# Mamba and local-attention blocks on eight cores: who splits a weight, in which form the decay sums run, and four reordered steps

## The chip, the cores and the metric

The kernel runs on the 8 cores of one Trainium2 chip. Every core runs the same program on its own half of one of four sequences, and no core talks to another. The metric is device time in microseconds (us) of the slowest core, as the median of several executions. Five engines of a core matter here. PE (TensorE) does matrix products and transposes, with the weight load shown apart as PEld. DVE (VectorE) and ACT (ScalarE) do elementwise work, POOL (GpSimd) does elementwise work more slowly, and SP (SyncE) issues DMAs. Each engine takes its own instructions strictly in order, and semaphores join the engines.

## The reference

The computed function is a sandwich of two residual blocks with layer norms. Cut to what matters:

```python
def _mamba_fwd(x, norm_scale, w_in, conv_weight, conv_bias, A_log, dt_bias, w_out):
    xn = x * rsqrt(mean(x * x, -1) + EPS) * norm_scale
    gate, ssm_in, dt_raw, B, C = split(xn @ w_in)                 # 512, 512, 8, 64, 64 columns
    h = silu(conv_bias + sum(conv_weight[k] * shifted(ssm_in, k) for k in range(4)))
    dt = softplus(dt_raw + dt_bias)
    A_bar = exp(-exp(A_log) * dt)                                 # per head, per token
    states[t] = A_bar[t] * states[t - 1] + B[t] * (dt[t] * h[t])
    y = (states @ C) * silu(gate)
    return x + y @ w_out

def _layer(x, wqkv, qs, ksc, wo, lg, lb, w1, b1, w2, b2):         # twice
    q, k, v = split(shift_token(x) @ wqkv)                        # 8 heads of 64
    q, k = rotary_xpos(l2norm(q) * qs, l2norm(k) * ksc)
    x = x + local_attention(q, k, v) @ wo                         # own and previous window of 128
    a, g = split(layernorm(shift_token(x)) * lg + lb) @ w1 + b1)
    return x + (a * gelu(g)) @ w2 + b2                            # 682 hidden columns

x = x + layernorm(mamba(layernorm(x)))
x = x + layernorm(two_layers(layernorm(x)))
```

All of it is float32. Products with projection weights keep float32 accuracy by splitting both sides into a high part, rounded to the faster type fp32r, and a low remainder: three fp32r products in place of one fp32 product. A name that ends in `_hi` or `_lo` is such a part.

## The kernel before

A core holds 8 tiles of 128 tokens. The mamba block works on 4 groups of 2 tiles (MG, MT). The attention and feed-forward layers work on tiles 3 to 7 (Q0 to TILES-1), the feed-forward part in two groups of 3 and 2 tiles (FGROUPS), each in 6 chunks of hidden columns (FC).

The order of the work is written out by hand, for each engine in a function of its own. In the mamba block a slot `s` (a function on each of the four engines, L572 on PE, L743 on ACT, L1020 on DVE, L1196 on POOL) joins three things. It takes tile `s + 1` into the state, gives the output of tile `s`, and does one half of the input projection of a later group (`half` 0 or 1). The steps that the change touches are these.

- `convolved` (L712, ACT): the SiLU of the four 128-column chunks of the convolution. Chunks 0 to 2 are convolved by DVE (`conv`, L930, three instructions of line L938 each), chunk 3 by PE (`convolve`, L505). Before, ACT takes chunk 3 last.
- `gate` (L517, PE): the gate projection of a tile, in every odd slot two of them. The second waits until all four SiLUs of the group are done (`m_silu`), since it overwrites the bank from which chunk 3 is read. `h_tokens` (L550) then transposes the convolved features, and DVE multiplies them by dt (`weighted`, xdt).
- `normed` (L453, PE): the transposes of the next group's normed input. For groups 2 and 3 it stands right behind `h_tokens`, led by three fillers (`keep_busy`, L448): products of constants that nobody reads.
- `decay_steps` (L1168, POOL) spreads dtA over a 128 x 1024 array, once from its high part and once from its low part (dAtri_hi, dAtri_lo). `decay_sums` (L541, PE) sums them with a triangular matrix in four fp32r products (L546, L547), and ACT takes the exponential (`decays`). DVE splits dtA at the end of `softplus_out`.
- `tail_statistics` and `tail_sum` (DVE): the layer norm of the mamba output; for tiles 2 and 3 both run at the end of slot 4.
- `ffn_weights_lo` (L1769, POOL): the low parts of the three feed-forward weight pieces, one per attention step. The third (w2, L1772) is in the last step, i = 7. SP waits for it before it loads the next layer's attention weights into the same buffer `stage` (`load_attention_weights`). ACT splits those in the first chunks of the feed-forward part (L1329) and DVE behind it (L1336).
- `residual` of the feed-forward part (DVE, L1987) adds a group's output to X. PE runs `project_v` of the next layer, the last `down`, and then, at the start of the next attention, `transpose_k` and `transpose_q`. DVE's answers to these are `keys_lo` and `queries_lo`, for which the first scores wait.

## Time and profile before

| | before |
|---|---|
| device time, median of 3 runs | 374.95 us (374.9 to 376.15) |
| the profiled execution: its own time | 375.61 us |
| its span on the slowest core (core 0) | 373.8 us |
| spans of the eight cores | 369.8 to 373.8 us |
| busy: PE, DVE, ACT, POOL | 328.6, 285.2, 226.7, 170.0 us |
| mean granted TensorE clock, core 0 | 0.954 of full speed |

The span runs from the first to the last instruction, and 1.8 us of the device time lie outside it. By time in the trace the mamba block fills some 0 to 130 us, the first layer's attention the time to 214 us and its feed-forward part that to 255 us, the second layer the rest. The granted clock takes two levels, 1.00 (2.4 GHz) and 0.50 (1.2 GHz).

### The profile page before, as it was taken

The numbers are of one execution on the slowest core, as the hardware profiler recorded it, in microseconds if no ns is written. First come the engines' busy times: TensorE is split into PE (matmuls) and PEld (weight loads), VectorE is DVE, ScalarE is ACT, GpSimd is POOL, SyncE is SP. The second block draws the span as 40 slices with busy tenths as digits, with TensorE's granted clock in tenths as the row PEclk, the third lists the DMA queues.
The fourth block names the chain that finished last, engine by engine and source line by source line (L and its number), as shares of the span: only waits on it lengthen the run. The fifth ranks groups of instructions, "written<-read, shape, count | busy, mean of one in ns | idle before, by whom it ended". The sixth has DMA issues, their size and how long they took to land.

```text
span 373.8 us, 6600 instructions; the slowest of 8 cores (369.8 to 373.8 us)
## 1 busy us (share of the span) xinstructions
PE 328.6 (88%) x2348; PEld 273.4 (73%) x2348; DVE 285.2 (76%) x815; ACT 226.7 (61%) x505; POOL 170.0 (45%) x159
## 2 busy tenths in 40 slices
PE   7877878989989998999994999996999999499991
PEld 4564756759867887778674999895787788499991
DVE  3664877888986877889888758885787977965675
ACT  0584956776563157788883865334888987563340
POOL 1203444715746685377966021135539676402022
PEclk9997999989999999999998799997899999789997
DMA  7900006000500000000000800060000000000001
GB/s 167 322 38 0 1 2 224 0 3 0 204 34 1 2 3 0 2 2 1 2 21 1 306 20 0 2 236 2 0 3 1 2 3 21 3 0 16 0 2 70
DMA packets 4902, 16.02 MB, mean 43 GB/s; under 512 B 646, under 2 KB 2054, under 8 KB 4358
## 3 DMA queue, kind: packets, MB, share of 16 engines
q1 hardware_dynamic: 4870, 15.60, 12.7%
q8 instruction: 19, 0.31, 0.3%
q14 instruction: 13, 0.11, 0.1%
HBM read 14.29 MB, written 0.66 MB: 40 GB/s over the span
## 4 chain that ended last, share of the span: by engine, by line
PE 41%; DVE 35%; ACT 9%; issue 7%; POOL 6%; POOLq 0%; DVEq 0%; ACTq 0%
PE psum L399 7%; DVE cacc L938 6%; PE psum L401 5%; PE psum L400 5%; DVE Pm L1637 5%; PE psum L451 5%; PE psum L1444 4%; POOL rnk L1745 3%; DVE ggT_lo L1984 2%; DVE gg L1978 2%; PE psum L1416 2%; ACT ggT_hi L1952 2%; PE psum L583 2%; POOL rk L1749 2%; PE psum L1426 2%
## 5 line engine op out<-in xcount | busy, mean ns | idle before, releaser
L1523 ACT ACTIVATE Pm<-Pm,nb,s8q 128x256 f32<-128x256 f32 x80 | 47.1, 590 | 16.6 <-DVE nb L1642 16.5
L1952 ACT ACTIVATE ggT_hi<-gg 128x384 fp32r<-128x384 f32 (+3 forms) x24 | 11.3, 472 | 31.5 <-DVE gg L1978 31.5
L938 DVE SCALAR_TENSOR_TENSOR cacc<-convx,msm,cacc 128x256 f32<-128x256 f32 x36 | 26.6, 741 | 3.9 <-ACT cacc L685 3.1
L1637 DVE CUSTOM_DVE_ANT_0 Pm<-psum,mask_sets 128x256 f32<-128x256 f32 x80 | 29.1, 420 | 0.0
L399 PE MATMUL psum<-hnT_hi,w_hi 128*128 128x384 f32 (+3 forms) x88 | 28.4, 323 | 0.3 <-DVE hnT_lo L1863 0.3
L1733 POOL TENSOR_TENSOR t<-t 128x512 f32<-128x512 f32 x10 | 12.9, 1295 | 34.6 <-DVE t L1354 34.6
L399 PE MATMUL psum<-wqkv_hi,hT_hi 128*128 128x512 f32 x64 | 27.8, 435 | 1.0 <-DVE hT_lo L1318 0.9
L400 PE MATMUL psum<-hnT_lo,w_hi 128*128 128x384 f32 (+3 forms) x88 | 27.2, 309 | 0.0
L401 PE MATMUL psum<-hnT_hi,w_lo 128*128 128x384 f32 (+3 forms) x88 | 27.1, 308 | 0.0
L401 PE MATMUL psum<-wqkv_hi,hT_lo 128*128 128x512 f32 x64 | 25.7, 401 | 0.0
L400 PE MATMUL psum<-wqkv_lo,hT_hi 128*128 128x512 f32 x64 | 25.7, 401 | 0.0
L1426 PE MATMUL psum<-squares_sb,Pm 128*128 128x128 f32 x160 | 22.8, 291 | 1.7 <-ACT Pm L1523 1.4
L451 PE MATMUL psum<-idle_data,ones 128*64 128x256 f32 x82 | 21.9, 425 | 2.5 <-DVE ones L1079 2.2
L1984 DVE TENSOR_TENSOR ggT_lo<-gg,ggT_hi 128x384 fp32r<-128x384 f32 (+3 forms) x24 | 13.9, 580 | 11.7 <-ACT ggT_hi L1952 11.7
L1426 PEld LDWEIGHTS psum<-squares_sb,Pm 128*128 128x128 f32 x160 | 19.7, 150 | 4.2 <-ACT Pm L1523 3.3
L399 PE MATMUL psum<-wo_hi,oT_hi 128*128 128x256 f32 x40 | 12.6, 315 | 10.1 <-DVE oT_lo L1664 10.1
L1444 PE MATMUL psum<-PT,V 128*64 128x128 f32 x320 | 21.4, 278 | 0.0
L1185 POOL TENSOR_TENSOR xw<-xdt,ecum 128x512 f32<-128x512 f32 x7 | 8.2, 1173 | 28.4 <-ACT etot L732 14.3
L399 PE MATMUL psum<-xnT_hi,win_hi 128*128 128x256 f32 x46 | 15.7, 341 | 4.8 <-DVE xnT_lo L928 2.8
L399 PE MATMUL psum<-w_hi,ggT_hi 128*128 128x256 f32 (+1 forms) x60 | 17.5, 291 | 2.6 <-DVE ggT_lo L1984 2.3
L451 PEld LDWEIGHTS psum<-idle_data,ones 128*64 128x64 f32 x82 | 12.1, 153 | 10.5 <-issue 3.1
L1444 PEld LDWEIGHTS psum<-PT,V 128*64 128x64 f32 x320 | 17.1, 136 | 3.0 <-issue 3.0
(248 smaller groups left out, 1137.0 us busy)
## 6 DMA issues: line engine op xcount, KB each, us to landing
stage<-wqkv SPq DMA_DIRECT2D x2, 1536.0 KB, 8.6
stage<-w SPq DMA_DIRECT2D x2, 1386.0 KB, 7.9
tab<-rot SPq DMA_DIRECT2D x2, 768.0 KB, 11.2
stage<-w SPq DMA_DIRECT2D x2, 768.0 KB, 9.4
stage<-w_in SPq DMA_DIRECT2D x2, 612.0 KB, 7.6
xin<-x_in SPq DMA_DIRECT2D x4, 256.0 KB, 10.4
stage<-wo SPq DMA_DIRECT2D x2, 512.0 KB, 9.4
stage<-w_out SPq DMA_DIRECT2D x1, 512.0 KB, 10.6
```

The source lines that it names most:

```text
L399: pe.matmul(dst, hi_w, hi_x, start=start, stop=False, skip_group_check=True)
L400: pe.matmul(dst, hi_w, lo_x, start=False, stop=False, skip_group_check=True)
L401: return pe.matmul(dst, lo_w, hi_x, start=False, stop=stop, skip_group_check=True)
L451: pe.matmul(psum[0:NS, bank, 0:2 * P], ones64[:], idle_data[:], start=True, stop=True, skip_group_check=True)
L938: ve.scalar_tensor_tensor(acc, convx[:, c, k:k + MW], convw[:, k, c:c + 1], acc, ALU.mult, ALU.add).then_inc(m_conv, 1)
L1426: last = pe.transpose(psum[:, 3 + 2 * g + j, at:at + P], Pm[:, 4 * g + 2 * j + a2, s, :], ident)
L1444: last = pe.matmul(psum[DH * j:DH * j + DH, 2, pair * P:(pair + 1) * P], V[:, tile % 3, head * DH:(head + 1) * DH], PT[:, 4 * g + 2 * j + ...
L1523: last = act.activation(Pm[:, at, :, :], Pm[:, at, :, :], ACT.Exp, bias=nb[:, head:head + 1], scale=s8q[:, head:head + 1], accum_out=rs[:, ...
L1637: last = ve.tensor_tensor_reduce(Pm[:, at].rearrange("p s k -> p (s k)"), psum[:, 3 + 2 * g + j, a2 * 2 * P:(a2 + 1) * 2 * P], mask, 1.0, ...
L1733: gp.tensor_tensor(t1[:, 1, :] if into is None else into[:], t1[:, 1, :], t2[:, 1, :], ALU.add).then_inc(a_ksum, 1)
L1952: act.activation(ggT_hi[0:w, c, 0:tokens(b)], gg[c % 2][0:w, 0:tokens(b)], ACT.Copy).then_inc(f_gghi, 1)
L1984: ve.tensor_tensor(ggT_lo[0:w, c, 0:tokens(b)], gg[c % 2][0:w, 0:tokens(b)], ggT_hi[0:w, c, 0:tokens(b)].bitcast(F32), ALU.subtract).then_ ...
```

## The change

It has five parts, each a few lines.

1. The decay sums use fp32. POOL makes one array dAtri per tile in place of two, PE makes two fp32 products in place of four fp32r ones, DVE no longer splits dtA (two small instructions per group less), and ACT no longer makes the rounded triangular matrix.
2. In even-half slots `decay_sums` comes ahead of the next group's transposes (`normed`), and the fillers there are gone.
3. ACT takes PE's chunk second in `convolved`, and the second `gate` waits for two SiLUs of the group in place of four.
4. DVE runs `tail_sum` for tiles 2 and 3 behind the next xdt, no longer at the end of slot 4.
5. DVE splits w2, in the last attention step ahead of its copy of the probabilities. At the border between the layers `transpose_k` comes ahead of the last `down`, and the last feed-forward residual comes behind `keys_lo`.

```diff
@@ mamba_tensor, normed
-                if g > 1:
-                    keep_busy(pe, 6, 3)
                 pe.wait_ge(m_xn, g + 1)
@@ gate
                 if t:
-                    pe.wait_ge(m_silu, CH * (g + 1))
+                    pe.wait_ge(m_silu, CH * g + 2)
@@ decay_sums
                 for i in range(2):
-                    pe.matmul(psum[:, 1 + i, :], tri_gt_r[:], dAtri_hi[:, 4 * i:4 * i + 4, :], start=True, stop=False)
-                    last = pe.matmul(psum[:, 1 + i, :], tri_gt_r[:], dAtri_lo[:, 4 * i:4 * i + 4, :], start=False, stop=True)
+                    last = pe.matmul(psum[:, 1 + i, :], tri_gt, dAtri[:, 4 * i:4 * i + 4, :], start=True, stop=True)
@@ slot (PE)
-                if half == 0 and g > 1:
-                    normed(g)
                 if half == 1:
                     conv_input(g, 2)
                 if NSTATE <= into < TILES:
                     decay_sums(into)
+                if half == 0 and g > 1:
+                    normed(g)
@@ convolved (ACT)
-                act.wait_ge(m_pconv, g + 1)
-                act.activation(hconv[b][:, CV, :], psum[:, 6 if g else 1, MW:2 * MW], ACT.Silu, ...)
+                    if c == 0:
+                        act.wait_ge(m_pconv, g + 1)
+                        act.activation(hconv[b][:, CV, :], psum[:, 6 if g else 1, MW:2 * MW], ACT.Silu, ...)
@@ softplus_out (DVE)
-                ve.tensor_copy(dtA_hi[b][:], dtA[b][:]).then_inc(m_dt_step, 1)
-                ve.tensor_tensor(dtA_lo[b][:], dtA[b][:], dtA_hi[b][:].bitcast(F32), ALU.subtract).then_inc(m_dtA, 1)
@@ slot (DVE)
                     tail_statistics(ve, 1)
-                    tail_sum(ve, 1)
@@ mamba_vector, behind the slots
             weighted(i, i // MT % 2, i % MT)
+            tail_sum(ve, 1)
             tail_x1_statistics(ve, 1)
@@ decay_steps (POOL)
-                for dst, part in ((dAtri_hi, dtA_hi), (dAtri_lo, dtA_lo)):
-                    last = gp.tensor_tensor(dst[:], ...)
+                gp.tensor_tensor(dAtri[:], tri_le..., dtA[b][:, t, :]..., ALU.mult).then_inc(m_dAtri, 1)
@@ attention_vector, step
                     attention_residual(ve, l, i - 1)
+                    ve.wait_ge(f_whi, 3 * l + 3)
+                    ve.wait_ge(f_wlo, 3 * l + 2)
+                    ve.tensor_tensor(w2_lo[:], w2_raw, w2_hi[:].bitcast(F32), ALU.subtract).then_inc(f_wlo, 1)
                     probs(i, 0)
@@ attention_vector, start of layer 1
                 keys_lo(ve, l, Q0)
+                group_residual(ve, l - 1, FG - 1)
                 queries_lo(ve, l, Q0)
@@ attention_gpsimd
-                if i > Q0 + 1:
+                if Q0 + 1 < i < TILES - 1:
                     ffn_weights_lo(i - Q0 - 2)
@@ ffn_tensor, group, and attention_tensor (where it is removed)
                     project_v(pe, l + 1, Q0)
+                    transpose_k(pe, l + 1, Q0)
                 down(G, b, FC - 1)
```

On PE in slot 1 (the end of the second gate, the transposes of tile 2, and what follows), before:

```order
L399 MATMUL psum<-win_hi,xnT_hi 128x512
L400 MATMUL psum<-win_lo,xnT_hi 128x512
L401 MATMUL psum<-win_hi,xnT_lo 128x512
L557 MATMUL psum<-squares_sb,hconv 128x128 x4
L451 MATMUL psum<-idle_data,ones 64x256 x3
L465 MATMUL psum<-squares_sb,xn 128x128 x4
L546 MATMUL psum<-dAtri_hi,tri_gt_r 128x512
L547 MATMUL psum<-dAtri_lo,tri_gt_r 128x512
L546 MATMUL psum<-dAtri_hi,tri_gt_r 128x512
L547 MATMUL psum<-dAtri_lo,tri_gt_r 128x512
```

and after:

```order
L394 MATMUL psum<-win_hi,xnT_hi 128x512
L395 MATMUL psum<-win_lo,xnT_hi 128x512
L396 MATMUL psum<-win_hi,xnT_lo 128x512
L549 MATMUL psum<-squares_sb,hconv 128x128 x4
L539 MATMUL psum<-dAtri,squares_sb 128x512 x2
L458 MATMUL psum<-squares_sb,xn 128x128 x4
```

The fillers have gone, and the decay products stand ahead of the transposes of xn.

On ACT in slot 2 (the SiLUs of group 2's convolution, with the split of attention weights among them, then gates and the normed input), before:

```order
L716 ACTIVATE hconv<-cacc,msm 128x256
L1329 ACTIVATE wqkv_hi<-stage 128x1536
L716 ACTIVATE hconv<-cacc,msm 128x256
L1329 ACTIVATE wqkv_hi<-stage 128x1536
L716 ACTIVATE hconv<-cacc,msm 128x256
L720 ACTIVATE hconv<-psum,msm 128x256
L1331 ACTIVATE wo_hi<-stage 128x1024
```

and after:

```order
L707 ACTIVATE hconv<-cacc,msm 128x256
L1314 ACTIVATE wqkv_hi<-stage 128x1536
L712 ACTIVATE hconv<-psum,msm 128x256
L707 ACTIVATE hconv<-cacc,msm 128x256
L1314 ACTIVATE wqkv_hi<-stage 128x1536
L707 ACTIVATE hconv<-cacc,msm 128x256
L1316 ACTIVATE wo_hi<-stage 128x1024
```

The chunk that comes from PSUM moved from the last place to the second.

On DVE in the last attention step (i = 7, each layer), before:

```order
L1837 TENSOR_SCALAR h_0<-h_0,fmv,frstd 128x128
L1624 TENSOR_TENSOR X<-X,psum 128x256
L1646 COPY PT<-psum 128x512
L1660 RECIPROCAL rinv<-rs 128x8
L1852 TENSOR_SCALAR hT<-psum,fsm 128x384 x2
```

and after:

```order
L1822 TENSOR_SCALAR h_0<-h_0,fmv,frstd 128x128
L1608 TENSOR_TENSOR X<-X,psum 128x256
L1669 TENSOR_TENSOR w_lo<-stage,w_hi 128x1536
L1630 COPY PT<-psum 128x512
L1644 RECIPROCAL rinv<-rs 128x8
L1837 TENSOR_SCALAR hT<-psum,fsm 128x384 x2
```

The low part of w2 stands between the residual and the first copy of transposed probabilities.

## Rows read from the trace of the kernel before

**Rows 1.** The page: engines on the chain that ended last.

```profile
PE 41%; DVE 35%; ACT 9%; issue 7%; POOL 6%; POOLq 0%; DVEq 0%; ACTq 0%
```

**Rows 2.** Chain in order of time: start us, duration us, instruction.

```profile
45.03 1.72 DVE cacc L938
46.77 2.01 DVE cacc L938
48.81 0.50 DVE cacc L938
...
55.01 0.23 PE psum L547
...
58.74 1.83 DVE dtu L949
...
69.44 2.01 DVE cacc L938
...
76.91 0.43 PE psum L400
```

**Rows 3.** Timeline of POOL: start, duration, line, instruction, idle before and releaser.

```profile
44.39 2.07 POOL L1175 TENSOR_TENSOR dAtri_hi<-squares_sb,dtA_hi 128x1024 fp32r<-128x1024 f32 x1
46.42 2.07 POOL L1175 TENSOR_TENSOR dAtri_lo<-squares_sb,dtA_lo 128x1024 fp32r<-128x1024 f32 x1
```

**Rows 4.** Timeline of PE, slots 0 to 3.

```profile
44.31 2.00 PE L513 MATMUL psum<-convx,tap_squares 128*128 128x256 f32 x8
...
50.35 0.47 PE L399 MATMUL psum<-win_hi,xnT_hi 128*128 128x512 f32 x1 [1.49 <-ACT hconv L720]
...
52.68 1.51 PE L451 MATMUL psum<-idle_data,ones 128*64 128x256 f32 x6 [0.25 <-ACT sgate L711]
...
76.30 0.62 PE L399 MATMUL psum<-win_hi,xnT_hi 128*128 128x512 f32 x1 [1.92 <-ACT hconv L720]
```

**Rows 5.** Stretches of 1 us: busy time, then granted clock (third number from the end).

```profile
77.00:78.00 1.00, 1.00 (x4) 0.71 (x4) 1.00 (x3) 0.58 (x2) 0.00 (x0) 0.50 0.06 16
...
258.00:259.00 1.00, 1.00 (x10) 1.00 (x12) 0.00 (x0) 0.36 (x2) 0.62 (x1) 0.50 0.00 0
```

**Rows 6.** Timeline of ACT, start of slot 1.

```profile
52.03 0.60 ACT L711 ACTIVATE sgate<-psum 128x512 f32<-128x512 f32 x1 [1.34 <-PE psum L401]
...
54.95 0.67 ACT L675 ACTIVATE xnT_hi<-psum 128x256 fp32r<-128x256 f32 x2
```

**Rows 7.** Timelines of POOL, DVE and PE in the first layer's last attention step.

```profile
200.77 3.42 POOL L1772 TENSOR_TENSOR w_lo<-stage,w_hi 128x1536 fp32r<-128x1536 f32 x1
...
201.90 2.31 DVE L1642 SCALAR_TENSOR_TENSOR nb<-mx,s8q 128x4 f32<-128x4 f32 x1
...
209.60 0.69 DVE L1646 COPY PT<-psum 128x512 f32<-128x512 f32 x1 [1.28 <-PE psum L1426]
...
204.96 0.55 PE L399 MATMUL psum<-wo_hi,oT_hi 128*128 128x256 f32 x1 [5.05 <-DVE oT_lo L1664]
```

**Rows 8.** Reload of `stage`: SP's issue, median us to landing, first readers on ACT and DVE.

```profile
204.22 0.34 SPq L429 DMA_DIRECT2D stage<-wqkv  x1
...
stage<-wo SPq DMA_DIRECT2D x1, 512.0 KB, 9.7
...
217.77 1.47 ACT L1329 ACTIVATE wqkv_hi<-stage 128x1536 fp32r<-128x1536 f32 x1
...
221.76 1.75 DVE L1336 TENSOR_TENSOR wqkv_lo<-stage,wqkv_hi 128x1536 fp32r<-128x1536 f32 x1
```

**Rows 9.** Timelines of POOL and DVE and the chain (last row), at the layer border.

```profile
252.81 1.04 POOL L1749 TENSOR_TENSOR rk<-t,rnk 128x512 f32<-128x512 f32 x1
...
255.26 0.69 DVE L1994 TENSOR_TENSOR X<-xb,psum 128x512 f32<-128x512 f32 x1 [1.13 <-PE psum L401]
...
257.06 0.68 DVE L1614 TENSOR_TENSOR qT_lo<-psum,qT_hi 128x512 fp32r<-128x512 f32 x1
...
257.84 1.65 PE psum L1416 x12
```

More of the change, by code:

```diff
@@ L195, in program @@
             dtA = [mb(f"dtA{b}", [P, MT, MH]) for b in range(2)]
-            dtA_hi = [mb(f"dtA_hi{b}", [P, MT, MH], F32R) for b in range(2)]
-            dtA_lo = [mb(f"dtA_lo{b}", [P, MT, MH], F32R) for b in range(2)]
-            dAtri_hi = mb("dAtri_hi", [P, MH, P], F32R)
-            dAtri_lo = mb("dAtri_lo", [P, MH, P], F32R)
+            dAtri = mb("dAtri", [P, MH, P])
             ecum = [mb(f"ecum{b}", [P, 2, MH]) for b in range(2)]
@@ L260, in program @@
         m_expA = sem("m_expA")
-        m_tri = sem("m_tri")
         m_btok = sem("m_btok")
@@ L642, in mamba_tensor @@
             normed(1)
-            pe.wait_ge(m_tri, 1)
             for s in SLOTS[:-2]:
@@ L718, in convolved @@
                         attention_weights_hi(act, 0, c)
-                act.wait_ge(m_pconv, g + 1)
-                act.activation(hconv[b][:, CV, :], psum[:, 6 if g else 1, MW:2 * MW], ACT.Silu, bias=convb[:, CV:CH]).then_inc(m_silu, 1)
+                    if c == 0:
+                        act.wait_ge(m_pconv, g + 1)
+                        act.activation(hconv[b][:, CV, :], psum[:, 6 if g else 1, MW:2 * MW], ACT.Silu, bias=convb[:, CV:CH]).then_inc(m_silu, 1)
             def small_decays(n, full):
@@ L782, in mamba_scalar @@
             normed(0)
-            act.activation(tri_gt_r[:], tri_gt, ACT.Copy).then_inc(m_tri, 1)
             act.activation(a_neg, a_neg, ACT.Exp).then_inc(m_expA, 1)
@@ L945, in softplus_in @@
                 ve.tensor_copy(Btok[b][:], bdt[:, :, 0:NS]).then_inc(m_btok, 1)
-                ve.wait_ge(m_dt_step, 8 * g + 1)
+                ve.wait_ge(m_dt_step, 6 * g + 1)
                 ve.tensor_scalar(dta[:], dtx[:], -1.0, None, ALU.mult).then_inc(m_dt_step, 1)
-                ve.wait_ge(m_dt_step, 8 * g + 2)
+                ve.wait_ge(m_dt_step, 6 * g + 2)
                 ve.tensor_tensor(dtu[:], dtx[:], dta[:], ALU.min).then_inc(m_dtu, 1)
@@ L1173, in decay_steps @@
                     gp.wait_ge(m_L, n - NSTATE)
-                for dst, part in ((dAtri_hi, dtA_hi), (dAtri_lo, dtA_lo)):
-                    last = gp.tensor_tensor(dst[:], tri_le.unsqueeze(1).broadcast_to([P, MH, P]),
-                                            part[b][:, t, :].bitcast(F32).unsqueeze(2).broadcast_to([P, MH, P]), ALU.mult)
-                last.then_inc(m_dAtri, 1)
+                gp.tensor_tensor(dAtri[:], tri_le.unsqueeze(1).broadcast_to([P, MH, P]),
+                                 dtA[b][:, t, :].unsqueeze(2).broadcast_to([P, MH, P]), ALU.mult).then_inc(m_dAtri, 1)
             def scan(n):
@@ L1968, in ffn_scalar, with group_residual @@
                         attention_weights_hi(act, l + 1, c)
+        def group_residual(ve, l, b):
+            G = l * FG + b
+            at, n = FGROUPS[b][0], len(FGROUPS[b])
+            ve.wait_ge(f_xb, ONE + G + 1)
+            ve.wait_ge(f_acc, G + 1)
+            for j in range(0, n, 2):
+                m = min(2, n - j)
+                last = ve.tensor_tensor(X[:, at + j:at + j + m, :], xb[:, j:j + m, :],
+                                        psum[:, 6 + j // 2, 0:m * D].rearrange("p (t d) -> p t d", t=m), ALU.add)
+            last.then_inc(f_X, 1)
         def ffn_vector(ve, l):
@@ L1985, in low @@
                                  ALU.subtract).then_inc(f_gglo, 1)
-            def residual(b):
-                G = l * FG + b
-                at, n = FGROUPS[b][0], len(FGROUPS[b])
-                ve.wait_ge(f_xb, ONE + G + 1)
-                ve.wait_ge(f_acc, G + 1)
-                for j in range(0, n, 2):
-                    m = min(2, n - j)
-                    last = ve.tensor_tensor(X[:, at + j:at + j + m, :], xb[:, j:j + m, :],
-                                            psum[:, 6 + j // 2, 0:m * D].rearrange("p (t d) -> p t d", t=m), ALU.add)
-                last.then_inc(f_X, 1)
             for b in range(FG):
@@ L2002, in ffn_vector @@
                     if c == 0 and b:
-                        residual(b - 1)
+                        group_residual(ve, l, b - 1)
                     gated(G, b, c)
@@ L2036, in ffn_vector @@
                             end_normalise(ve, 0)
-            residual(FG - 1)
+            if l == LAYERS - 1:
+                group_residual(ve, l, FG - 1)
         def ffn_gpsimd(gp, l):
```

19 lines of the change are left out of this document (6 added, 13 removed).

## The prediction, made before the changed kernel ran

> **What bounds the kernel now.** I read the chain that ended last first. It lies 41% on PE and 35% on DVE [rows 1], so no engine is the bound: the time is a relay between PE, DVE and ACT, and a step is worth only what it takes out of the relay at its place. I then read that chain in order of time next to the timeline of each engine, and last the granted clock in short stretches.
>
> Two patterns stand out. First, DVE instructions that normally take 0.50 us stretch to the length of a POOL instruction beside them. In slot 0 the three convolution steps take 1.72, 2.01 and 0.50 us [rows 2], while POOL makes dAtri_hi to 46.46 and dAtri_lo to 48.49 [rows 3]: each of the first two steps ends when a POOL instruction ends. The same happens to dtu at 58.74 (1.83 us for 16 columns), to a step at 69.44 [rows 2], and to nb in the last attention step, 2.31 us for four columns, beside POOL's split of w2 [rows 7]. Second, in each odd slot PE waits for the SiLU of its own chunk before the second gate (1.49 and 1.92 us [rows 4]), and ACT then waits for that gate (1.34 us [rows 6]). At 76.3 us the clock had moreover fallen to 1.2 GHz behind PE's idle stretch [rows 5], and the gate's products took 0.43 us each in place of 0.23 [rows 2].
>
> **The mamba block, part by part.** I walk the relay slot by slot and carry how far ahead of before it is.
>
> Group 0 loses the two splits of dtA, 0.2 us each on the path: 0.4 ahead. In slot 0 dAtri_lo is gone; one POOL instruction can hold one DVE step, so the second step takes 0.50 in place of 2.01: 1.5 more, 1.9 ahead when the last SiLU starts. In slot 1 PE runs the second gate right behind the first, during its former wait. ACT's gates end at about 50.5 (52.63 before); then come xn, a table load and the small exponentials, unchanged. Group 2's transposed input is read by ACT at 52.95 in place of 54.95: **2.0 ahead**. The order of decay sums and transposes costs nothing here. The fp32 decay sums run from about 50.3 to 52.1, and xn is ready at 51.4; ACT, still at its table load, is later than PE.
>
> The price of fp32: PE's four 256-column fp32 products take 1.84 us from start to start (44.31, a span of 2.00 with the tail of the last; eight instructions in the row [rows 4]), 0.46 each. So 512 columns take 0.92, and two of them 1.84 us. An fp32r one takes 0.23 in the chain [rows 2], four take 0.94. Each of the six tiles thus costs PE 0.9 us. Bounds are 0 (PE waits anyway) and 0.9 per tile (PE is last), 0 to 5.4 us in all. By the timeline of PE, it waits behind the decays of tiles 2 and 3 (0.5 and 1.0 us), and those of 4 and 6 are covered by ACT's table load. Behind those of tiles 5 and 7 PE runs without a pause into the next product, so these two are on the path: 1.8 us.
>
> The second block at 58.74 goes too (1.83 to 0.2), which brings the exponential and the next projections forward: **3.4 ahead** at slot 2, as 0.2 is left to other waits. The third at 69.44 goes (1.5): DVE's last convolution is 4.85 ahead, the last SiLU 4.5, because ACT now waits for PE's chunk between two SiLUs with weight splits between. In slot 3 the early gate, the missing wait and the missing 1.2 GHz stretch give 1.6 more: **6.1 ahead**. From there PE is nearly full, and the decays of tile 5 take 0.9 back (5.6 with small gains). In slot 5 the early gate gives 1.1, the fp32 decays of tile 6 take it back, since xdt is behind PE now, and tail_sum behind xdt costs 0.2 (0.91 us of work, most of it beside from_state): 5.8. The decays of tile 7 cost 0.9: **4.9 to 5.0 us at the end of mamba.** Bounds: 2 us, if the reduced blocks are followed by PE waits of the same size, and 7 us, if fp32 hides in tiles 5 and 7 as well.
>
> **The split of w2.** DVE takes 1.75 us for the same 128x1536 form [rows 8], POOL 3.42 [rows 7]. The block on nb (2.31 against 0.16) goes, in each layer: DVE is 2.1 ahead at oT_lo. PE's output projection can start at 202.8 in place of 204.96, the residual is done at 206.2, and the split occupies DVE to 207.9. The transposed probabilities are there at about 207.4, so DVE's copy starts 0.5 late: 1.6 to 1.7 us ahead of the 209.60 of before [rows 7]. Layer 1: **1.6 us gained.** Bounds 1.0 and 2.1.
>
> In layer 0 the split has a second customer: SP. It issued the reload of stage at 204.22, right when POOL ended, and wo landed 9.7 us after its own issue 0.4 later, at 214.3 [rows 8]. The split now ends at 207.9, so in old time the data is there at 218.0. ACT wanted it at 217.77 before, and wants it 1.6 earlier now, at 216.2. It waits 1.8 us, and behind that wait in its queue stand the GELUs on which the chain runs (ACT's weight split, GELU, DVE's product). The 1.6 is lost and about 0.3 more. Layer 0: **−0.3 us**, with bounds −1.0 and +1.6 (if the reload is faster, or the chain has room).
>
> **The border between the layers.** rk is ready at 253.85 (252.81 + 1.04), but PE transposed it only behind the last down, which waits for ggT_lo until 254.1; the residual then sat at 255.26 to 255.95, ahead of the keys. The first scores start at 257.84, when qT_lo ends [rows 9]. Now PE transposes k at 253.9, the keys end by 255.85, the residual fills the time in which ACT copies q, and qT_lo ends at 257.3 (rq is not ready before 255.3, so it can't be earlier). **0.4 us gained.** Bounds 0 and 0.7. The clock was at 1.2 GHz here [rows 5]; if it stays at 2.4, the scores (1.65 us [rows 9]) and the six products of the key projection behind them (0.43 each at 1.2 GHz, as in rows 2) take half: another 2 us.
>
> **Sum.** 5.0 − 0.3 + 1.6 + 0.4 = 6.7 us. Against the profiled execution, 375.6 − 6.7 = 368.9. That execution lies 0.66 us above the median of the runs, so I forecast 368.3 us.
>
> **Rivals.**
> A. The blocks move and don't go: what remains of POOL's work (xw, std, one dAtri, z) meets other DVE steps, and PE's extra 0.9 is on the path in four tiles. For it: z at 73.03 also holds a convolution step. Against it: half of dAtri's time is really gone. Mamba gives 2 us, the whole 3.7: 371.3 us. The Trainium skill (SBUF — State Buffer, the section on SBUF's two sides) has the rule for this mechanism: VectorE and GpSimd lock one port pair for a whole instruction, also when VectorE reads SBUF twice against a GpSimd instruction that reads it. By it every later meeting holds DVE in full, as the steps of 1.72 and 2.01 us [rows 2] bear out.
> B. The clock is kindlier. The layer border stays at 2.4 GHz (2 us), or the reload doesn't stop ACT (1.8 us): 366.4 us. For it: PE is busy earlier at the border. Against it: PE is still idle for 1.3 us twice there.
> C. Slower than before, by the clock. The fillers at 52.68 [rows 4] and 79.83 kept PE busy while ACT worked. Without them PE idles about 1.5 us ahead of each group's projection, as it idled 1.92 us before the fall at 76.3. That fall made the gate and the transposes take about 1.5 us more (six products at 0.43 in place of 0.23, and four transposes). A fall in each of slots 1 to 6 costs six times that, 9 us: 377.3. It is slower than before from the fifth such fall on (6.7 / 1.5 = 4.5). Against it: after the waits of 1.49 us at 50.35 [rows 4] and 1.57 us at 43.7 the clock stayed at 2.4. The Trainium skill (TensorE: Matmul & The Clock Gate, Part 1) says that the default is throttled and that activity releases it, which speaks for this rival; the fall behind 1.92 us of idle time [rows 4, 5] agrees.
> D. It doesn't do what it says: ACT waits long for PE's chunk in second place. PE's chunk was done at 46.1, before ACT's second SiLU ended; only slot 2, where it comes at 68.3, costs 0.2 us. This changes nothing in the time beyond the forecast's own range.
>
> **Numbers.** The forecast (367.3 to 369.8) has 0.50, A 0.20, B 0.20, C 0.04; 0.06 is left for a chance that none names, half of it around no change. Range: 365.2 to 372.0, which takes in A and B with their bounds. A measurement can tell about 0.5% (1.9 us) from no change: faster than 373.1 has 0.91, within 0.5% 0.05, slower 0.04.
>
> **What would show it.** In the new profile: DVE's group cacc has a mean near 0.60 us in place of 0.74 and dtu no 1.8 us instance; PE has no wait for the fourth SiLU; nb takes 0.16 us in both layers; ACT's first wqkv_hi of layer 1's weights shows a wait of about 1.8 us for the DMA, and the same place in layer 1's feed-forward part has none; decay products take 1.84 us a tile. The tile 7 decays should start some 5.8 us earlier than 118.0. The prediction is wrong if the granted clock shows new stretches at 0.50 between 50 and 100 us, or if PE's decays push from_state in slots 1 to 3.

## The result, and the profile after

The changed kernel takes **371.46 us** (median of 5 runs, 369.81 to 376.92) against 374.95 us before. The ratio is **0.9885, 95% interval 0.9855 to 0.9914**; a run of 376.92 us, disturbed on one die, is left out of it, and without that run the median is 370.85 us. A second measurement of the same kernel, below, gave 0.9881. So the change is worth 4.3 us. The forecast was 368.3 us and its range 365.2 to 372.0: the time lies inside, near the upper end, and the forecast itself is 3.2 us too low (2.3 by the ratio).

The profiled run took 370.24 us. The first view is its spans by core:

```profile
core 0: 367.1 us, clock 0.960
core 1: 363.6 us, clock 0.959
core 2: 363.9 us, clock 0.965
core 3: 368.4 us, clock 0.956
core 4: 367.0 us, clock 0.961
core 5: 363.1 us, clock 0.959
core 6: 363.7 us, clock 0.965
core 7: 367.9 us, clock 0.955
```

Four cores stand near 363.6 us and four near 367.6. Before, all eight lay between 369.8 and 373.8. The time is that of the slowest core, so part of the gain went into this split. The page of core 3, the slowest, has the chain's shares by engine, and the group of the convolution steps:

```profile
PE 44%; DVE 32%; POOL 8%; ACT 7%; issue 6%; DMA 3%; POOLq 0%; DVEq 0%; SPq 0%; ACTq 0%
...
L929 DVE SCALAR_TENSOR_TENSOR cacc<-convx,msm,cacc 128x256 f32<-128x256 f32 x36 | 21.4, 597 | 5.3 <-ACT cacc L676 4.4
```

Against [rows 1], DVE has less of the chain and a transfer has entered it. The mean convolution step takes 0.597 us (0.74 before). The timeline of DVE on core 3 shows that the blocks of [rows 2, 7] are gone:

```profile
44.60 2.83 DVE L929 SCALAR_TENSOR_TENSOR cacc<-convx,msm,cacc 128x256 f32<-128x256 f32 x3
...
56.64 0.17 DVE L940 TENSOR_TENSOR dtu<-dtx,dta 128x16 f32<-128x16 f32 x1
...
200.46 0.16 DVE L1626 SCALAR_TENSOR_TENSOR nb<-mx,s8q 128x4 f32<-128x4 f32 x1
...
202.41 1.75 DVE L1669 TENSOR_TENSOR w_lo<-stage,w_hi 128x1536 fp32r<-128x1536 f32 x1
```

The three steps of slot 0 need 2.83 us (4.3 before, from 45.03 to 49.31 in [rows 2]), dtu 0.17 in place of 1.83, nb 0.16 in place of 2.31. The timeline of PE on core 3, where [rows 4] had fillers:

```profile
50.17 1.88 PE L539 MATMUL psum<-dAtri,squares_sb 128*128 128x512 f32 x4
...
54.09 0.39 PE L394 MATMUL psum<-xnT_hi,win_hi 128*128 128x256 f32 x1 [1.60 <-DVE xnT_lo L919]
...
56.24 0.42 PE L394 MATMUL psum<-xnT_hi,win_hi 128*128 128x256 f32 x1
```

The fp32 decay sums take 1.88 us a tile (1.84 forecast). PE is idle for 1.60 us ahead of group 2's projection, and 2 us later its products take 0.42 us in place of 0.28. The stretches of 1 us on core 3 say why (granted clock, third number from the end):

```profile
55.00:56.00 1.00, 0.53 (x5) 0.44 (x5) 0.87 (x2) 0.38 (x1) 1.00 (x1) 1.00 0.91 332
56.00:57.00 1.00, 1.00 (x6) 0.79 (x4) 0.78 (x4) 0.00 (x0) 0.57 (x1) 0.52 1.40 344
...
58.00:59.00 1.00, 1.00 (x6) 0.93 (x5) 0.68 (x3) 0.99 (x2) 0.00 (x0) 0.50 0.92 381
...
221.00:222.00 1.00, 1.00 (x5) 1.00 (x4) 0.41 (x2) 0.93 (x2) 1.00 (x1) 0.50 0.07 16
```

The clock falls to 1.2 GHz at 56 us; before, no core had a fall there. A second new one stands at 220 us. Ahead of it, the reload of `stage` on core 3 (SP's issue, ACT's first reader, PE's next wait):

```profile
204.19 0.35 SPq L424 DMA_DIRECT2D stage<-wqkv  x1
...
214.75 1.49 ACT L1314 ACTIVATE wqkv_hi<-stage 128x1536 fp32r<-128x1536 f32 x1 [2.43 <-DMA stage<-wo]
...
218.98 0.36 PE L394 MATMUL psum<-w_hi,ggT_hi 128*128 128x256 f32 x1 [2.93 <-DVE X L1608]
```

The same on core 6, one of the fast four:

```profile
203.13 0.35 SPq L424 DMA_DIRECT2D stage<-wqkv  x1
...
211.17 1.47 ACT L1314 ACTIVATE wqkv_hi<-stage 128x1536 fp32r<-128x1536 f32 x1
```

The queue's issues between 200 and 216 us give the time to landing, on core 3 and then on core 6:

```profile
stage<-wqkv SPq DMA_DIRECT2D x1, 1536.0 KB, 8.7
stage<-wo SPq DMA_DIRECT2D x1, 512.0 KB, 10.1
```

```profile
stage<-wqkv SPq DMA_DIRECT2D x1, 1536.0 KB, 6.7
stage<-wo SPq DMA_DIRECT2D x1, 512.0 KB, 7.5
```

ACT waits for both transfers, and the smaller one, wo, lands last. On core 3 ACT wants the weights 8.1 us after SP's first issue and has them after 10.6, so it waits 2.43 us; on core 6 wo is 2.6 us quicker and nothing waits. The split of the cores is this: cores 0, 3, 4 and 7 wait for the reload (2.37, 2.43, 1.42, 1.23 us) and have spans of 367.0 to 368.4; cores 1, 2, 5 and 6 don't wait and have 363.1 to 363.9. On cores 0, 3 and 4 the clock falls behind that wait. Core 7 has another reason too: a long early stretch at 1.2 GHz (21 to 31 us) had put it 2.3 us or more behind every other core before the second attention step (151.3 us against 147.0 to 149.0).

The spread of the loads could have been read before the change. In the trace of the kernel before, wo landed 7.2 to 7.9 us after its issue on cores 1, 3, 4 and 7, and 9.4 to 10.1 us on cores 0, 2, 5 and 6.

How far the changed kernel is ahead, by the starts of the same DVE instruction in two traces. The middle column compares the slowest cores (before core 0, after core 3), on whose rows the forecast rests. The last compares core 3 of before with core 6 of after, which have the same early stretch at 1.2 GHz (42 to 46 and 41 to 45 us) and none at 76 us. In that column 0.37 us stood there at 15 us already, ahead of every changed step. The first pair also has one early stretch in common (32 to 39 us), but only core 0 of before has the one at 76 us:

| place | forecast | slowest cores | matched cores |
|---|---|---|---|
| xnT_lo, group 2 | 2.0 | 2.1 | 1.0 |
| yi, tile 2 | 3.4 | 1.3 | 0.3 |
| xnT_lo, group 3 | 6.1 | 4.6 | 2.4 |
| yi, tile 7 (end of mamba) | 4.9 to 5.0 | 4.0 | 1.7 |
| qT_lo, second of attention | 4.9 to 5.0 | 3.6 | 1.35 |
| gg, first of layer 0 | 6.6 | 5.55 | 3.2 |
| gg, last of layer 0 | 4.7 | 1.9 | 3.2 |
| qT_lo, last of layer 1 | 5.1 | 2.6 | 3.85 |
| gg, last of layer 1 | 6.7 | 5.3 | 6.55 |

### The profile page after: what moved, and what is told of

Its sections match the earlier page's. It is cut to its first block, busy times and chain, and to the rows that moved or that the text cites. A ratio compares the mean times of both kernels' runs of the same rounds, so it can differ in the third digit from the quotient of the medians.

```text
span 368.4 us, 6564 instructions; the slowest of 8 cores (363.1 to 368.4 us)
## 1 busy us (share of the span) xinstructions
PE 328.8 (89%) x2336; PEld 271.8 (74%) x2336; DVE 275.3 (75%) x809; ACT 227.1 (62%) x504; POOL 151.5 (41%) x151
## 4 chain that ended last, share of the span: by engine, by line
PE 44%; DVE 32%; POOL 8%; ACT 7%; issue 6%; DMA 3%; POOLq 0%; DVEq 0%; SPq 0%; ACTq 0%
PE psum L394 7%; PE psum L396 6%; PE psum L395 6%; DVE Pm L1621 6%; PE psum L1429 4%; PE psum L446 4%; POOL rnk L1733 4%; DMA stage<-wo 3%; PE psum L575 2%; POOL rk L1737 2%; DVE cacc L929 2%; PE psum L1401 2%; PE psum L1358 2%; DVE gg L1975 2%; DVE ggT_lo L1981 2%
## 5 line engine op out<-in xcount | busy, mean ns | idle before, releaser
L929 DVE SCALAR_TENSOR_TENSOR cacc<-convx,msm,cacc 128x256 f32<-128x256 f32 x36 | 21.4, 597 | 5.3 <-ACT cacc L676 4.4
L446 PE MATMUL psum<-idle_data,ones 128*64 128x256 f32 x70 | 18.9, 432 | 2.2 <-DVE ones L1065 2.2
L1975 DVE SCALAR_TENSOR_TENSOR gg<-psum,fsm,gel 128x384 f32<-128x384 f32 (+3 forms) x24 | 13.1, 546 | 8.3 <-ACT gel L1932 8.0
L1733 POOL TENSOR_TENSOR rnk<-ss,mhalf 128x8 f32<-128x8 f32 x11 | 18.4, 1668 | 0.9
```

Source lines behind the costliest of these rows:

```text
L446: pe.matmul(psum[0:NS, bank, 0:2 * P], ones64[:], idle_data[:], start=True, stop=True, skip_group_check=True)
L929: ve.scalar_tensor_tensor(acc, convx[:, c, k:k + MW], convw[:, k, c:c + 1], acc, ALU.mult, ALU.add).then_inc(m_conv, 1)
L1733: gp.tensor_tensor(rnk[:], ss[:, 1, :], mhalf8[:], ALU.pow).then_inc(a_rnk, 1)
L1975: ve.scalar_tensor_tensor(gg[c % 2][0:w, 0:tokens(b)], psum[0:w, 4 - 2 * (c % 2), 0:tokens(b)], b1c[l][0:w, 0, c:c + 1], gel[c % 2][0:w, 0 ...
```

## The experiments

All ratios are against the kernel before, 5 rounds each; the changed kernel stands at 0.9883, the mean of its two. 0.001 is 0.375 us. "Undo" means the changed kernel with one part as before. The last two columns are the mean over all cores and runs of the core's span, and the mean of the slowest core's. The moved `tail_sum` and the new order of `decay_sums` and `normed` were not taken back one by one, so no run here shows what they are worth.

| kernel | ratio, 95% interval | mean span | slowest |
|---|---|---|---|
| before | 1 | 371.3 | 373.2 |
| changed, both times | 0.9885, 0.9881 | 365.8 | 369.0 |
| e1 split on POOL | 0.9902 (0.9880 to 0.9924) | 367.9 | 369.4 |
| e2 early reload | 0.9823 (0.9797 to 0.9849) | 364.4 | 366.5 |
| e3 fillers | 0.9836 (0.9806 to 0.9866) | 363.7 | 367.0 |
| e4 fp32r hi and lo | 0.9982 (0.9957 to 1.0007) | 369.2 | 372.4 |
| e5 old border | 0.9906 (0.9877 to 0.9935) | 366.5 | 370.0 |
| e6 short sums | 0.9892 (0.9860 to 0.9925) | 365.0 | 369.5 |
| e7 late SiLU | 0.9925 (0.9895 to 0.9955) | 366.7 | 370.7 |
| e8 e2 and e3 | 0.9766 (0.9734 to 0.9798) | 362.7 | 364.7 |
| e10 e8, border filled | 0.9710 (0.9675 to 0.9745) | 360.7 | 362.4 |
| e11 before, bare | 1.0004 (0.9981 to 1.0026) | 371.4 | 373.4 |
| e12 e6, filled | 0.9832 (0.9807 to 0.9858) | 363.5 | 367.4 |

**e1, the split back on POOL.** Undo of the DVE split:

```diff
-                    ve.tensor_tensor(w2_lo[:], w2_raw, w2_hi[:].bitcast(F32), ALU.subtract).then_inc(f_wlo, 1)
...
+                    gp.tensor_tensor(w2_lo[:], w2_raw, w2_hi[:].bitcast(F32), ALU.subtract).then_inc(f_wlo, 1)
```

> The changed kernel, but the third feed-forward weight is split by POOL again, in the last attention step of both layers. The changed kernel stands at 0.9885 of the one before. Theory (the split on DVE lost 1.7 us in layer 0, by the late reload of stage and a clock fall behind it, and gained 2.8 in layer 1): this kernel is 1.1 us slower than the changed one, 0.9915 of before. nb takes about 2.3 us again once in each layer, ACT's first wqkv_hi of layer 1's weights waits for the DMA for less than 0.5 us in place of 2.43, and the 1.2 GHz stretch at 220 to 223 us is gone. Forecast's own sizes (-0.3 and +1.6): 1.3 us slower. Rival (the split is hidden on either engine): no difference, 0.9885.

The profiled core 6 has the block back (timeline of DVE) and no wait for the reload (timeline of ACT):

```profile
197.06 2.31 DVE L1626 SCALAR_TENSOR_TENSOR nb<-mx,s8q 128x4 f32<-128x4 f32 x1
```

```profile
212.91 1.47 ACT L1314 ACTIVATE wqkv_hi<-stage 128x1536 fp32r<-128x1536 f32 x1
```

No core of this run waits there, and none has a stretch at 1.2 GHz between 207 and 250 us. The ratio is 0.9902: 0.7 us slower than the changed kernel, inside the interval, and 2.1 us slower in the mean core. The split on DVE is worth 2 us to a core and almost nothing to the slowest one, which is the one that waits for the reload.

**e2, the reload in pieces.** Only 300 of the 3072 columns of wqkv, and wo, overlap w2. The lines of SP (ACT's waits for the pieces are changed to match, not shown):

```diff
+            sp.wait_ge(f_wlo, 3 * l - 1)
+            sp.dma_start(stage[:, 0:3 * INNER], wqkv[l][:, 0:3 * INNER]).then_inc(a_raw0, 16)
+            sp.dma_start(stage[:, 3 * INNER:KD * W1], wqkv[l][:, 3 * INNER:KD * W1]).then_inc(a_raw, 16)
+            sp.wait_ge(f_wlo, 3 * l)
+            sp.dma_start(stage[:, KD * W1:rows], wqkv[l][:, KD * W1:rows]).then_inc(a_raw, 16)
+            sp.dma_start(stage[:, rows:rows + PAIRS * D], wo[l]).then_inc(a_raw, 16)
```

> The changed kernel, but the reload of stage in layer 0 is cut in pieces: what does not overlap the third feed-forward weight (2772 of 3072 columns of wqkv) is loaded as soon as the first two weights are split, and only the rest and wo wait for DVE's split. Theory (the reload wait costs 2.5 us, and the clock fall at 220 us follows from it, 1.1 more): ACT's wqkv_hi has no wait for a DMA, the stretch at 1.2 GHz at 220 to 223 us is gone, and the time is 2.5 to 3.6 us below the changed kernel, 0.980 of before. Rival (the chain through the feed-forward part is bound by PE and DVE, and ACT's wait only fills slack): within 0.5 us of the changed kernel, 0.987 to 0.9885.

On core 0, SP issues the first pieces at 191.8 us, and ACT's reader has no wait (timelines of SP and ACT):

```profile
191.80 0.41 SPq L426 DMA_DIRECT2D stage<-wqkv  x1
...
204.54 0.43 SPq L430 DMA_DIRECT2D stage<-wo  x1
```

```profile
212.22 1.47 ACT L1327 ACTIVATE wqkv_hi<-stage 128x1536 fp32r<-128x1536 f32 x1
```

0.9823, 2.3 us faster than the changed kernel, a little under the 2.5 to 3.6 expected. No core waits for the reload, and none has a stretch at 1.2 GHz between 207 and 249 us. Core 3 here and core 3 of the changed kernel have the same stretches up to 203 us, and from one to the other the last gg is 3.5 us earlier. The reload wait is shown to be a cause.

**e3, fillers ahead of group 2's projection.**

```diff
             def b_and_dt(g):
+                if g == 2:
+                    keep_busy(pe, 5, 3)
                 pe.wait_ge(m_xnT_lo, g + 1)
```

> The changed kernel with three filler products (fp32, 256 columns, about 1.4 us together, in an unused bank) ahead of group 2's first projection, in the idle time of 1.60 us at 52.5 us. Theory (PE's idle time there, which the removed fillers used to fill, lets the clock fall at 56.0 to 59.4 us and costs 1.9 us of the relay): no row of that stretch shows 1.2 GHz, from_state of tile 2 is about 3.2 us ahead of the kernel before in place of 1.3, and the time is 1.9 us below the changed kernel, 0.9835 of before. Rival (the clock falls there whatever PE does in those 1.6 us, or later waits take it up): no difference, 0.9885. If the clock fall is worth it only in part, between them.

Core 5, the slowest (timeline of PE, then the stretch of 56 us):

```profile
52.45 1.51 PE L446 MATMUL psum<-idle_data,ones 128*64 128x256 f32 x6
54.12 0.39 PE L394 MATMUL psum<-xnT_hi,win_hi 128*128 128x256 f32 x1 [0.17 <-DVE xnT_lo L921]
```

```profile
56.00:57.00 1.00, 1.00 (x10) 0.65 (x8) 0.81 (x4) 0.31 (x2) 0.60 (x1) 1.00 1.20 356
```

The fillers delay nothing, and no core of the run has a stretch at 1.2 GHz between 47 and 195 us. The ratio is 0.9836, 1.8 us below the changed kernel. Core 5 had the same stretch at 1.2 GHz at 32 to 39 us as core 0 of before; against that core it is 2.9 us ahead at tile 2's yi and 5.5 at the end of mamba, where the forecast said 3.4 and 5.0.

**e4, the decay sums in two halves.** Undo of the fp32 sums (and of one POOL instruction for two):

```diff
-                    last = pe.matmul(psum[:, 1 + i, :], tri_gt, dAtri[:, 4 * i:4 * i + 4, :], start=True, stop=True)
+                    pe.matmul(psum[:, 1 + i, :], tri_gt_r[:], dAtri_hi[:, 4 * i:4 * i + 4, :], start=True, stop=False)
+                    last = pe.matmul(psum[:, 1 + i, :], tri_gt_r[:], dAtri_lo[:, 4 * i:4 * i + 4, :], start=False, stop=True)
```

> The changed kernel, but with the decay sums of before: dtA split in two, POOL makes dAtri_hi and dAtri_lo, and PE adds up four fp32r products a tile. Order of the sums, missing fillers and all else as changed. Theory (three blocks of DVE by POOL, 1.5 to 1.6 us each, and 0.4 in group 0 come back, and PE's fp32 price of 1.8 us on the path goes): 3 us slower than the changed kernel, 0.9965 of before; dtu shows an instance of about 1.8 us and cacc a mean near 0.74 us. Rival A (the blocks only moved): less than 1 us slower, 0.9885 to 0.991. Rival (fp32's price was hidden in every tile): 5 us slower, 1.002.

The view by operation of DVE on core 4 has the old mean, and the tile dtu its long instance (min, median, max in ns):

```profile
L937 DVE SCALAR_TENSOR_TENSOR cacc<-convx,msm,cacc 128x256 f32<-128x256 f32 x36 | 26.6, 740 | 3.6 <-ACT cacc L683 2.8
...
L948 DVE TENSOR_TENSOR dtu<-dtx,dta x4: 175/176/1821, 18.7 to 84.3; 128x16 f32<-128x16 f32 x4
```

0.9982: without this part nearly the whole gain of the change is gone, 3.7 us of 4.4. But the larger share of that is the clock's. All eight cores show a stretch at 1.2 GHz that begins between 106 and 109 us, which no core of the changed kernel has. Core 3 here and core 4 of the changed kernel start alike and have the same stretches up to then (41 to 46 and 55 to 60 us). Between them tile 5's yi, ahead of the new stretch, is 1.2 us later, and tile 6's, behind its beginning, 3.5 us. So the blocks less the price of fp32 are worth 1.2 us on this pair up to there, not the 3 of the theory, and 2.3 us came where the clock had fallen. (This kernel with its idle time filled was not run.) That the blocks didn't just move is shown by the rows of DVE, where dtu and the steps have their short times in the changed kernel; by its size without the clock, 1.2 us, rival A (under 1 us) is nearer than the theory.

**e5, the old border.** Undo: `transpose_k` of layer 1 behind the last `down`, the last residual ahead of the keys.

> The changed kernel with the border between the layers as before: PE transposes k behind the last down product, and the last group's residual stands ahead of the keys on DVE. The changed kernel stands at 0.9885 of the one before (0.9855 to 0.9914). Theory (the step is worth the 0.4 us by which the first scores came earlier): 0.9896. Rival (the earlier keys also keep the clock at 2.4 GHz in layer 1's first step, worth 2 us): 0.994, and this kernel alone shows the stretch at 1.2 GHz at 251 to 261 us. Rival (slack): 0.9885.

0.9906, 0.9 us slower than the changed kernel; the mean core 0.7 us. The interval can't tell this from the 0.4 of the theory or from none. Both kernels have a stretch at 1.2 GHz at the border on all cores, so the rival that the earlier keys keep the clock there falls.

**e6, the price of the fp32 sums alone.**

```diff
-                    last = pe.matmul(psum[:, 1 + i, :], tri_gt, dAtri[:, 4 * i:4 * i + 4, :], start=True, stop=True)
+                    for _ in range(2):
+                        last = pe.matmul(psum[:, 1 + i, :], tri_gt_r[:], dAtri[:, 4 * i:4 * i + 4, :], start=True, stop=True)
```

> The changed kernel, but POOL writes its one dAtri rounded to fp32r, and PE forms each decay sum with two fp32r products of 512 columns, of which the second only writes the same sum again. The low half of the decays' input is left out, so that this kernel has the one POOL instruction of the changed kernel and the 0.94 us a tile of PE of the kernel before. Forecast's step (fp32 costs 0.9 us on the path for tiles 5 and 7 alone): 1.8 us below the changed kernel, 0.9837 of before. Rival (PE always has room): 0.9885. Rival (on the path in all six tiles): 5.4 us, 0.974; tile 6, where DVE waited 2.11 us for PE ahead of xdt, would be the first to join: 2.7 us, 0.981.

0.9892: nothing gained. The trace says otherwise for single cores. Core 3 here and core 2 of the changed kernel have the same stretches at 1.2 GHz up to 100 us (41 to 45 and 55 to 58). Between them the starts of yi for tiles 2 to 7 differ by 0.8, 0.8, 1.6, 1.55, 2.3 and 2.35 us: the fp32 sums are on the path for three tiles, 0.8 us each. Cores 1, 3 and 7 end at 360.6 to 361.0, below every core of the changed kernel's profiled run; they also lack the stretch at 198 us that all its cores show. But PE is idle longer ahead of tile 5's products, 1.44 us on all eight cores, and on cores 0, 4 and 5 the clock falls behind that. The timeline of PE and the stretch of 106 us on core 5:

```profile
103.00 3.40 PE L578 MATMUL psum<-xdt,Lx 128*128 128x64 f32 x16 [1.44 <-DVE yi L989]
```

```profile
106.00:107.00 1.00, 1.00 (x6) 0.50 (x5) 0.00 (x0) 0.00 (x0) 0.93 (x1) 0.50 0.00 0
```

On core 3 the wait is the same and the clock stays:

```profile
102.86 1.97 PE L578 MATMUL psum<-xdt,Lx 128*128 128x64 f32 x16 [1.44 <-DVE yi L989]
```

```profile
106.00:107.00 1.00, 1.00 (x11) 1.00 (x10) 1.00 (x3) 0.71 (x2) 1.00 (x2) 1.00 0.00 0
```

The same place on core 3 of the changed kernel, where the fp32 sums fill part of it:

```profile
105.45 1.97 PE L575 MATMUL psum<-xdt,Lx 128*128 128x64 f32 x16 [0.67 <-DVE yi L984]
```

In e4, the other kernel with short sums in the new order, this wait was 1.61 us on core 0, and the clock fell behind it on all eight cores. The kernel before, with its short sums, waits only 0.52 to 0.53 us there, and on none of its cores does the clock fall there.

**e12, the same with that idle time filled.**

```diff
+                if n == TILES - 3:
+                    pe.wait_ge(m_sgate, MT * (MG - 1))
+                    keep_busy(pe, 6, 3)
                 pe.wait_ge(m_M, ONE + n - NSTATE + 1)
```

> The kernel e6_short (one rounded dAtri, two short fp32r products a decay sum; the low half of the decays' input is left out) with three fillers in PE's idle time of 1.44 us ahead of tile 5's products of the decays with xdt. In e6_short the output of tile 6 came 2.3 us earlier than in the changed kernel on cores with the same clock up to there, but four of eight cores then had a new stretch at 1.2 GHz between 103 and 117 us, and the slowest core gained nothing (0.9892 against 0.9885). Theory (fp32's longer sums cost 2.3 us of the relay but fill PE's idle time, which keeps the clock; filled otherwise, the cost shows): no stretch at 1.2 GHz between 103 and 117 us on any core, ratio 0.982 to 0.984. Rival (the stretch has nothing to do with that idle time): stretches stay, 0.989. Rival (fillers delay what they stand before): 0.986 or more with no stretch.

Three cores had that stretch in e6, not the four of the text above. No core has it here. Core 5, which had it in e6 (timeline of PE, then the stretch of 106 us):

```profile
99.77 1.51 PE L448 MATMUL psum<-idle_data,ones 128*64 128x256 f32 x6
101.28 1.97 PE L581 MATMUL psum<-xdt,Lx 128*128 128x64 f32 x16
```

```profile
106.00:107.00 1.00, 1.00 (x13) 0.96 (x11) 0.42 (x1) 0.00 (x0) 0.48 (x1) 1.00 0.00 0
```

The ratio is 0.9832: 2.2 us below e6, 1.9 below the changed kernel. The price of the fp32 sums is real, and in the changed kernel it is paid back by the clock that the same products keep.

**e7, the SiLU of PE's chunk last.** Undo: the SiLU of CV behind the loop, and `pe.wait_ge(m_silu, CH * (g + 1))`.

> The changed kernel, but ACT's SiLU of PE's own convolution chunk stands last again and PE's second gate waits for it. Forecast's walk gives the early gate 1.6 us in slot 3 and 1.1 in slot 5, less 0.2 in slot 2: 2.5 us slower than the changed kernel, 0.995 of before, with PE waits of 1.5 to 2 us for hconv in the odd slots. Rival (ACT, not PE, is what the relay runs on in odd slots, so that the second gate's start has slack): less than 0.5 us, 0.9885 to 0.990.

0.9925, 1.6 us slower; the mean core 0.9 us. But the waits that were expected don't show: on no core does PE wait for hconv ahead of a gate. On core 1, PE's second gate of slot 3 (72.21) stands right behind the first:

```profile
71.80 0.39 PE L396 MATMUL psum<-win_hi,xnT_lo 128*128 128x512 f32 x1
72.21 0.47 PE L394 MATMUL psum<-win_hi,xnT_hi 128*128 128x512 f32 x1
```

Against core 2 of the changed kernel (same early stretches) core 1 is 0.17 us behind at tile 2's yi and 0.44 from tile 3's on, and 0.14 of that stood there at 15 us already. With the convolution steps no longer blocked, the fourth SiLU is in time anyway. So the early gate is worth 0.3 us on this pair. The rest of the 1.6 us I can't place; the interval is 2.3 us wide.

**e8, both repairs,** e2 and e3 together.

> The changed kernel with both repairs: three fillers in PE's idle time ahead of group 2's first projection, and the reload of stage in layer 0 cut so that only what overlaps the third weight waits for its split. Each alone gave 0.9836 and 0.9823 against 0.9885 for the changed kernel. Theory (two places one behind the other in the relay, so they add up): 0.9774, 366.2 us. Rival (they share a gain, since both stem from the clock): 0.981 to 0.982.

0.9766, 365.8 us: they add up to within 0.4 us, and the cores lie together again (361.5 to 364.0 in the profiled run). Both losses stand one behind the other in the relay.

**e9, the changed kernel again.**

> The changed kernel itself once more, for the spread of its cores. The time is that of the slowest core, and in the runs so far the cores of one program had their 1.2 GHz stretches at different places. Theory (the change took more from the mean core than from the slowest): ratio 0.9885, the mean over cores and runs of the core spans about 5.5 us below that of the kernel before, the slowest core's about 4.2 below, and a distance from fastest to slowest core near 6 us against 3.5 before. Rival (the spread in the first comparison was chance): both gain the same.

0.9881 (0.9844 to 0.9918). Over the ten runs of both times the mean core is 5.5 us below before, the slowest 4.2, and the cores lie 6 us apart against 3.5. The spread is no chance.

**e10, fillers at the border too.** `keep_clock` forms 256 fp32 columns from `squares_sb` in bank 4:

```diff
                     project_v(pe, l + 1, Q0)
+                    keep_clock(pe, 2)
                     transpose_k(pe, l + 1, Q0)
...
                 transpose_q(pe, l, Q0)
+                keep_clock(pe, 3)
```

> The changed kernel with both repairs (0.9766 together), and fillers at the border between the layers too: two of 0.46 us in PE's idle time of 1.2 us ahead of k's transposes, three in that of 1.46 us ahead of the first scores. Forecast's rival B (the clock at the border stays at 2.4 GHz, and the relay takes all of it): no stretch at 1.2 GHz between 245 and 262 us, 2 us less, 0.9713. Rival (the stretch goes, but PE's products there are covered by the maxima and rotations on DVE): less than 0.7 us, 0.975 to 0.9766. Rival (the fall stays, or moves on): 0.9766.

On core 0 the fillers fit into the idle time and the clock stays (PE, then the stretch of 250 us; after that the same stretch of core 0 of e8):

```profile
247.99 1.46 PE L457 MATMUL psum<-squares_sb 128*128 128x256 f32 x6
249.62 0.39 PE L1421 MATMUL psum<-kT_hi,qT_hi 64*128 64x256 f32 x2 [0.16 <-issue]
```

```profile
250.00:251.00 1.00, 1.00 (x13) 0.81 (x10) 0.27 (x2) 0.29 (x2) 0.00 (x0) 1.00 0.06 16
```

```profile
250.00:251.00 1.00, 1.00 (x3) 0.81 (x3) 1.00 (x7) 0.00 (x0) 0.00 (x0) 0.50 0.08 16
```

No core of e10 has a stretch at 1.2 GHz between 202 and 308 us, and all of e8 have one at the border. 0.9710, **364.2 us**: 2.1 us below e8 (2.0 in the mean core), the 2 us of the forecast's rival B. This version beats both kernels, by 10.9 us the one before.

**e11, the kernel before without its fillers.** The only edit is that `keep_busy(pe, 6, 3)` is left out.

> The kernel before with nothing changed but that the fillers ahead of the transposes of groups 2 and 3 are left out. Theory (a filler is worth what it keeps of the clock): the cores show a stretch at 1.2 GHz that begins between 52 and 60 us, as all did in the changed kernel but two, and the time is 1.5 to 2 us above before, 1.0045. Rival (in this kernel other work of PE, three products more a tile, keeps the clock there): 1.000. Rival (the fillers stood in the way of the transposes): faster, 0.998.

1.0004, so my theory falls here. Cores 0, 1 and 3 do show the stretch (56 to 61 us), and cores 1 and 3 end at 370.1 as the best cores of before do. So in this kernel the fall costs nothing, and the filler buys nothing; the 1.83 us block on dtu stands in the same place [rows 2], which may be what covers it. That was not tried. On the other five cores the clock didn't fall there at all. PE's idle time lies in two pieces here, 1.23 us ahead of the transposes and 0.97 us ahead of group 2's projection, and in the changed kernel in one of 1.60 us. So the fall there goes with the fillers' absence and the new order of decay sums and transposes together; no run takes the order back alone.

## Why the forecast came out 3 us low, point by point

- **POOL's blocks go** (slot 0, dtu, slot 2, nb): they went, but they were worth less than forecast. The three steps of slot 0 take 2.83 us together, dtu 0.17, nb 0.16. On the pair of slowest cores this gave 2.1 us at group 2's xnT_lo against 2.0 forecast. On the matched pair it gave 1.0, with 0.37 of that from the start. There PE's own chunk ran at 1.2 GHz and took 3.67 us in place of the 2.00 of [rows 4], and the second gate had no wait that could go. PE was last in that slot, not DVE (timeline of PE, core 3 of before):

```profile
42.15 3.67 PE L513 MATMUL psum<-convx,tap_squares 128*128 128x256 f32 x8
...
48.23 0.44 PE L399 MATMUL psum<-win_hi,xnT_hi 128*128 128x512 f32 x1
```

  A fourth block of the same kind, in slot 4, stands in no step of the forecast and went as well: three steps took 3.33 us at 97.72 on core 0 of before, and take 1.51 us on core 3 of after.

```profile
97.72 3.33 DVE L938 SCALAR_TENSOR_TENSOR cacc<-convx,msm,cacc 128x256 f32<-128x256 f32 x3
```

  The Trainium skill (SBUF — State Buffer, the section on SBUF's two sides) has the rule that I cited at rival A, that the port pair is held for a whole instruction. The traces agree where a POOL instruction is put back beside the step: dtu takes 1.82 us again in e4, nb 2.31 us in e1. But none of the remaining POOL instructions hit dtu or nb, so the blocks did not move as rival A had it.
- **"3.4 ahead at slot 2"** is the first step that failed on the cores on whose rows the forecast rests: it was 1.3. Rival C's mechanism came, once, at 56 us, on six of eight cores (on all eight in the profile of e9). It was also the sign that I had named for being wrong, a new stretch at 0.50 between 50 and 100 us. I had given it 0.04 as a fall in every slot, because after waits of 1.49 and 1.57 us the clock had stayed, and had priced a single fall at nothing in the forecast. Its price of 1.5 us for one fall was right: e3 is 2.9 us ahead at that place in place of 1.3. The removed fillers were part of the change, and their removal should have been a term: 1.8 us by e3. The Trainium skill (TensorE: Matmul & The Clock Gate, Part 1: throttled by default, released by activity) speaks for it, and e3 agrees.
- **The price of fp32**, 1.8 us in tiles 5 and 7: it was 2.35 us, in tiles 3, 5 and 7, so a little under-sized. (The walk through the slots also charges tile 6, which the paragraph on the price had called covered.) What I missed is its other side: the same products kept PE busy where it would have waited 1.44 us, and so kept the clock (e6, e12).
- **The gate's early start**, 1.6 us in slot 3 and 1.1 in slot 5: mis-sized. On matched cores it is 0.3 us (e7). The 1.6 also counted the missing fall at 76.3 us, which only cores 0 and 2 of before had. The mamba block gained 4.0 us against core 0 and 1.7 between matched cores; of these 2.3 us some 1.2 come from that fall and 1.1 from slot 0.
- **The split of w2, layer 1**: 1.6 forecast, 2.7 measured on both pairs of cores. In both layers the block on nb is gone; the stretch at 1.2 GHz behind the step also shrank, and this I had not counted. In layer 1 it went from 319 to 326 us on core 3 of before to 314 to 318 on core 6 of after. The one of layer 0 shrank in the same way, from 6.8 to 3.4 us on all eight cores.
- **The split of w2, layer 0**, −0.3: the mechanism was right (SP's reload behind the split, ACT's wait, GELUs behind it), the wait 2.43 us in place of 1.8. Mis-sized was what follows: the first gg is 5.55 us ahead on the slowest core, the last 1.9, because the clock fell behind PE's wait of 2.93 us. From the last attention step to the end of the part that is −1.7. On core 6 it is +1.85, since the load was quicker. That the cores could differ stood nowhere in the forecast.
- **The border**, 0.4: 0.3 at the first scores and another 0.3 to 0.4 behind them; e5 says 0.9, which its interval can't tell from these. The fall stayed, as forecast, and rival B's price for it was right (e10).
- **The end of mamba**, 4.9 to 5.0 us, doesn't follow from its own terms. 6.1 less 0.9 for tile 5, plus 1.1 for the gate, less 0.9 for tile 6, 0.2 for tail_sum and 0.9 for tile 7 is 4.3. "Small gains" of 0.4 have no row, and 5.6 + 1.1 − 0.9 − 0.2 is 5.6, not 5.8. The tile 7 decays started 4.8 us earlier (113.22 against 118.00), not 5.8.
- **The sum** of 6.7 us agrees with the matched cores' 6.55 only because errors cancel: mamba 3.3 too much, layer 0 2.2 too little, layer 1 1.1 too little, the rest small. From the slowest cores it is 5.3, from the medians 3.5, by the ratio 4.3. The last step from one trace to the metric failed: I took one core's gain for that of the slowest of eight.

## What to carry to other kernels

A program on eight cores ends with its slowest core, so read the spans and the granted clock of every core, and size each step on a pair of cores with the same clock history. A filler that fits into PE's idle time, or a longer product there, is worth what the clock it keeps saves behind it, and removing either is a term of the sum. That term can be nothing, as in the kernel before (e11), so it has to be measured in the kernel in question. When an undo brings back a stretch at 1.2 GHz, size the part itself ahead of that stretch: of e4's 3.5 us on matched cores only 1.2 stood there. When a split or copy is moved to a faster engine, look at who reloads the buffer behind it: here one later DMA issue made four cores of eight wait, and took back on three of them more than the move gave on all.
